# Layer 4 graph network on one core: a bound for the value range in three attention layers, another order of two chunks, and the keys of the first chunk inside the last loop

## The edit

It has three parts. In the first three layers the range of v is no longer measured: a bound 8.1 times the norm of the weight column that gives v is worked out once at the start, and the grid is made from v and that bound in one operation; the fourth layer still measures. At the end of a loop's first chunk the last two products no longer wait behind the sums of the last pair, which come after the first two masks of the second chunk; the second chunk keeps the old order. In the fourth layer `keys(0)` moves into the loop ahead of the last pair, and eight scores of the first chunk (of the blocks whose keys are then ready) and their maxima run between the steps of the second chunk's chain to its keys; the tiles of the first chunk lie rotated by eight in memory (`kept`). The numbers of the unread fills change too, and in the turn from the third to the fourth layer `features` stands ahead of `w_rows`. `part_of`, `link` and `signal` are as before; `row_parts`, `clip`, `variance` and `features` too.

```diff
         N_C = 7
+        def kept(c, k):
+            return att[c][:, (k + CB) % NB if c == 0 else k, :]
+
         def blocks(c, hh):
...
                 inverse_root(part_of(rr, c), part_of(var, c))
+            pool.wait_ge(normsq_ready, 1)
+            pool.tensor_tensor(norm[:], normsq[:], mhalf[:, 0:FIX], ALU.pow).then_inc(norm_ready, 1)
             for c in range(NCH):
...
                         square(2 * GAT - 2)
-                    if k == 14 and l == 3:
+                    if k == 13 and l == 3:
                         centred_copy(0)
...
                     w_broadcast(2 * l + 2)
-            square(2 * GAT - 1)
-            centred_copy(1)
-            kq_rows(0)
-            kq_rows(1)
-
             def stored(c, k):
                 s = NB * c + k
                 act.wait_ge(s_ready, s + 1)
-                act.activation(att[c][:, k, :], X[s % 2][:], ACT.Copy).then_inc(s_stored, 1)
+                act.activation(kept(c, k), X[s % 2][:], ACT.Copy).then_inc(s_stored, 1)
             def lower_row(c):
...
                                ACT.Copy).then_inc(y_ready, 1)
-            for k in range(NB):
+            kq_rows(0)
+            square(2 * GAT - 1)
+            stored(0, 0)
+            centred_copy(1)
+            for k in range(1, CB):
+                stored(0, k)
+            kq_rows(1)
+            for k in range(CB, NB):
                 stored(0, k)
...
             for l in range(GAT):
-                if l == 0:
-                    value_range(0)
-                else:
+                if l == 3:
                     repeat(X[0], 9)
...
                 if l:
-                    repeat(M, 12)
+                    repeat(M, 19)
                 pe.wait_ge(nv_ready, 4 * (l + 1))
...
                             mask(l, c, k + 3)
-                            sums(l, c, k + 1)
                         elif c == 0:
                             mask(l, 1, 0)
                             mask(l, 1, 1)
+                        if c == 0 or p < NB // 2 - 1:
+                            sums(l, c, k + 1)
                         if c == 0:
...
                                 centre_again(0)
-                            if p == 7:
+                            if p == 6:
                                 keys(0)
                 total(l, 1)
                 repeat(X[0], 2)
                 reciprocal_rows(l, 1)
                 if l < 2:
                     centre_old(2 * l + 3)
-                repeat(X[0], 2)
-                if l < 2:
+                    repeat(X[0], 3)
                     centre(2 * l + 3)
-                if l < 3:
                     w_rows(2 * l + 2)
-                if l < 2:
                     variances(2 * l + 3)
                     repeat(X[0], 2)
+                    features(2 * l + 3)
+                if l == 2:
+                    repeat(X[0], 12)
+                    features(2 * l + 3)
+                    w_rows(2 * l + 2)
                 if l < 3:
-                    features(2 * l + 3)
                     w_broadcast(2 * l + 2)
-                    repeat(X[0], 2)
-                    value_range(l + 1)
-            first_turn(0)
-            mlp(1)
-            repeat(X[1], 3)
-            centre_mlp(1)
-            repeat(X[1], 3)
-            variances(7)
-            centre_again(1)
-            repeat(X[1], 3)
-            keys(1)
-            first_turn(1)
-            key_rows(0)
-            key_rows(1)
-
+                    repeat(X[0], 3 if l == 2 else 7)
+                if l == 2:
+                    value_range()
             def score(s):
...
                 last.then_inc(zT_psum, 1)
-            pe.wait_ge(kT_ready, 2 * NCH)
-            pe.wait_ge(y0_ready, NCH)
-            for s in range(NB + 1):
+            key_rows(0)
+            mlp(1)
+            pe.wait_ge(kT_ready, 2)
+            score(0)
+            centre_mlp(1)
+            score(1)
+            variances(7)
+            centre_again(1)
+            score(2)
+            first_turn(0)
+            keys(1)
+            for s in range(3, CB):
                 score(s)
+            key_rows(1)
+            pe.wait_ge(y0_ready, 1)
+            first_turn(1)
+            pe.wait_ge(kT_ready, 3)
+            for s in range(CB, NB):
+                score(s)
+            pe.wait_ge(kT_ready, 4)
+            score(NB)
             for k in range(NB):
                 if k < NB - 1:
                     score(NB + k + 1)
                 if k == 0:
+                    pe.wait_ge(y0_ready, 2)
                     max_columns(0)
...
                 v = uv[par][:, :, 1]
+                if l < FIX:
+                    signal(dve.scalar_tensor_tensor(gridz[:], v.unsqueeze(2).broadcast_to([P, NB, WIN]),
+                                                    istep[:, l:l + 1], win.unsqueeze(1).broadcast_to([P, NB, WIN]),
+                                                    ALU.mult, ALU.add), grid_ready, l + 1)
+                else:
+                    value_range()
+                dve.tensor_scalar(level[:].bitcast(i16), gridz[:], 0.0, float(TOP), ALU.max,
+                                  ALU.min).then_inc(level_ready, 1)
+                if l < FIX:
+                    shares(l)
+
+            def shares(l):
+
+                v = uv[l % 2][:, :, 1]
+                dve.tensor_scalar(v8[l % 2][:], v, 1 - SLOPE, None, ALU.mult)
+                dve.tensor_scalar(v2[l % 2][:], v, SLOPE, None, ALU.mult)
+
+            def value_range():
+
+                v = uv[1][:, :, 1]
                 dve.tensor_reduce(vext[:, 0:1], v, AX.X, ALU.max)
                 dve.tensor_reduce(vext[:, 1:2], v, AX.X, ALU.min, negate=True).then_inc(vext_ready, 1)
-                dve.tensor_scalar(v8[par][:], v, 1 - SLOPE, None, ALU.mult)
-                dve.tensor_scalar(v2[par][:], v, SLOPE, None, ALU.mult)
-                if l == 0:
-                    convert(5)
-                dve.wait_ge(vrow_psum, l + 1)
+                shares(3)
+                dve.wait_ge(vrow_psum, 1)
                 link(dve.tensor_reduce(rowx[:], X[1][0:2, 0:P], AX.X, ALU.max))
                 dve.tensor_scalar(diag2[:], ident[0:2, 0:2], rowx[:], None, ALU.mult).then_inc(diag_ready, 1)
-                if l == 0:
-                    convert(6)
-                dve.wait_ge(range_psum, l + 1)
+                dve.wait_ge(range_psum, 1)
                 link(dve.tensor_copy(rng[:, 0:2], X[1][:, 0:2]))
                 link(dve.tensor_scalar(rng[:, 2:3], rng[:, 0:1], rng[:, 1:2], 1e-30, ALU.add, ALU.max))
                 link(dve.tensor_scalar(rng[:, 2:3], rng[:, 2:3], 1.0 / SPAN, None, ALU.mult))
                 link(dve.reciprocal(rng[:, 3:4], rng[:, 2:3]))
                 link(dve.tensor_scalar(vz[:], v, rng[:, 1:2], rng[:, 3:4], ALU.add, ALU.mult))
-                link(dve.tensor_tensor(gridz[:], vz[:].unsqueeze(2).broadcast_to([P, NB, WIN]),
-                                       win.unsqueeze(1).broadcast_to([P, NB, WIN]), ALU.add))
-                dve.tensor_scalar(level[:].bitcast(i16), gridz[:], 0.0, float(TOP), ALU.max,
-                                  ALU.min).then_inc(level_ready, 1)
-                dve.tensor_scalar(nv[:, 0:1], rng[:, 2:3], -1.0, None, ALU.mult)
-                dve.tensor_scalar(nv[:, 1:2], rng[:, 2:3], float(LOW * WIN), rng[:, 1:2], ALU.mult,
+                signal(dve.scalar_tensor_tensor(gridz[:], vz[:].unsqueeze(2).broadcast_to([P, NB, WIN]), -SPAN / 2,
+                                                win.unsqueeze(1).broadcast_to([P, NB, WIN]), ALU.add, ALU.add),
+                       grid_ready, 4)
+                dve.tensor_scalar(nvs[:, 3:4], rng[:, 2:3], -1.0, None, ALU.mult)
+                dve.tensor_scalar(nvb[:, 3:4], rng[:, 2:3], float(LOW * WIN + LEAN), rng[:, 1:2], ALU.mult,
                                   ALU.add).then_inc(nv_param, 1)
+
+            def weight_squares():
+
+                dve.wait_ge(prep_ready, 3)
+                dst = wt4[0:F, 0:FIX, 0, F + 1:F + 2].rearrange("p l t -> p (l t)")
+                dve.tensor_tensor(wsq[:], dst, dst, ALU.mult).then_inc(wsq_ready, 1)
+
+            def weight_norms():
+                dve.wait_ge(norm_psum, 1)
+                dve.tensor_scalar(normsq[:], X[1][:, 0:FIX], 1e-30, None, ALU.max).then_inc(normsq_ready, 1)
+
+            def value_bounds():
+
+                dve.wait_ge(norm_ready, 1)
+                link(dve.tensor_tensor(bound[:], norm[:], normsq[:], ALU.mult))
+                link(dve.tensor_scalar(bound[:], bound[:], REACH, None, ALU.mult))
+                link(dve.tensor_scalar(step[:], bound[:], 2.0 / SPAN, None, ALU.mult))
+                link(dve.reciprocal(istep[:], step[:]))
+                dve.tensor_scalar(nvs[:, 0:FIX], step[:], -1.0, None, ALU.mult)
+                signal(dve.scalar_tensor_tensor(nvb[:, 0:FIX], step[:], float(LOW * WIN + LEAN), bound[:], ALU.mult,
+                                                ALU.add), nv_param, 1)
             def top_codes(l):
```

(91 more changed lines are left out.)

## What the kernel has to compute

```python
# GAT layer: one head, adjacency 2048 x 2048
Wh = h @ W
e = leaky_relu((Wh @ a1)[:, None] + (Wh @ a2)[None, :], 0.2)
h = elu(softmax(where(adj > 0, e, -9e15), axis=1) @ Wh)
# third block: two such layers, h = 0.2 * x + 0.8 * layer, then
out = concat([x, h1, h2]) @ mlp_w + mlp_b
# fourth block
h = h - h.mean(-1); h = h / max(norm(h), 1e-12)
a = softmax((h @ w_k) @ (h @ w_q).T / sqrt(8)) * adj
a = a / a.sum(-1)
result = a @ h + (a @ a) @ h / 2 + (a^4) @ h / 6     # the powers as the loop forms them
```

## Baseline

| what | value |
|---|---|
| median of 3 runs | 678.42 us (673.24 to 678.65) |
| the profiled execution | 678.56 us, its span 676.5 us |
| busy: TensorE / VectorE / ScalarE / GpSimd | 87% / 54% / 41% / 4% |
| mean granted TensorE clock | 0.934 |
| last adjacency block lands | 52.9 us |
| the 64 level matmuls start: layer 2 / layer 4 | 155.43 us / 363.36 us |
| last row sums of layer 4 end | 452.2 us |
| first score tile starts | 480.16 us |
| first running maximum starts | 483.14 us |

### Its profile

The page is one execution under the profiler, slowest core; times in us unless marked ns, Lnnn a source line. Parts: engine busy times, 40 slices in busy tenths (PEclk is TensorE's granted clock), DMA queues, the critical chain, the costliest instruction groups (busy, mean ns, idle before and its releaser), DMA issues.

```text
span 676.5 us, 7526 instructions
## 1 busy us (share of the span) xinstructions
PE 586.6 (87%) x3167; PEld 196.9 (29%) x3167; DVE 366.5 (54%) x515; ACT 278.6 (41%) x297; POOL 29.1 (4%) x27
## 2 busy tenths in 40 slices
PE   5434999998999998999979899988679898999997
PEld 3301222343222333122234122235223231333332
DVE  2876756537656537665644675624599968100001
ACT  1564545433545432544532554432577765200000
POOL 0400000200000100000000000012000000000000
PEclk9556999999999999899997899999699998899999
DMA  9990000000000000000000000000000000000000
GB/s 361 357 360 7 1 0 1 1 0 1 1 1 0 1 1 1 0 1 1 0 1 1 0 1 1 0 1 1 0 0 1 1 0 1 1 0 1 1 0 32
DMA packets 3041, 19.33 MB, mean 29 GB/s; under 512 B 320, under 2 KB 320, under 8 KB 960
## 3 DMA queue, kind: packets, MB, share of 16 engines
q1 hardware_dynamic: 2864, 17.83, 6.7%
q10 hardware_dynamic: 144, 1.03, 0.5%
HBM read 18.33 MB, written 0.52 MB: 28 GB/s over the span
## 4 chain that ended last, share of the span: by engine, by line
PE 64%; DVE 19%; ACT 7%; issue 5%; DMA 2%; POOL 1%; POOLq 0%; DVEq 0%; ACTq 0%
PE PROD L632 14%; PE X L842 8%; PE S L644 8%; PE X L624 8%; PE PROD L842 7%; DVE X L1064 5%; DVE aB L1273 5%; ACT big L362 3%; PE X L523 2%; PE M L610 2%; PE S L857 2%; DMA big<-in_adjT 2%; DVE big L1051 1%; DVE nadj L1172 1%; POOL rr L301 1%
## 5 line engine op out<-in xcount | busy, mean ns | idle before, releaser
L362 ACT ACTIVATE big<-X,v 128x1024 f32<-128x1024 f32 x128 | 137.3, 1111 | 154.9 <-PE X L624 154.4
L1064 DVE SCALAR_TENSOR_TENSOR X<-wB,v,aB 128x1024 f32<-128x1024 f32 x128 | 161.5, 1290 | 71.2 <-ACT big L362 69.8
L632 PE MATMUL PROD<-big,Wh 128*64 128x512 f32 x512 | 130.8, 631 | 3.6 <-ACT big L362 3.4
L624 PE MATMUL X<-nadj,bigI 128*128 128x512 bf16 x256 | 73.4, 391 | 23.9 <-DVE X L1064 23.7
L644 PE MATMUL S<-big,onesf 128*32 128x512 f32 x512 | 68.2, 605 | 5.3 <-ACT big L362 5.3
L632 PEld LDWEIGHTS PROD<-big,Wh 128*64 128x64 f32 x512 | 31.2, 139 | 84.9 <-ACT big L362 45.7
L624 PEld LDWEIGHTS X<-nadj,bigI 128*128 128x128 bf16 x256 | 16.3, 97 | 102.4 <-DVE X L1064 66.3
L842 PE MATMUL PROD<-nadj,Wh 128*64 128x512 f32 x128 | 31.0, 614 | 2.9 <-ACT nadj L458 2.9
L301 POOL TENSOR_TENSOR rr<-var,mhalf 128x8 f32<-128x8 f32 x8 | 16.9, 2114 | 377.2 <-DVE var L965 377.2
L610 PE MATMUL M<-big,level 128*32 128x512 fp8e4 x256 | 19.5, 440 | 15.4 <-ACT big L401 8.6
L842 PE MATMUL PROD<-big,Wh 128*64 128x512 f32 x128 | 31.3, 606 | 0.7 <-ACT big L458 0.6
(11 more groups left out here) (254 smaller groups left out, 583.4 us busy)
## 6 DMA issues: line engine op xcount, KB each, us to landing
big<-in_adjT SPq DMA_DIRECT2D x13, 1024.0 KB, 7.9
aB<-in_adjT SPq DMA_DIRECT2D x3, 1024.0 KB, 9.1
cst<-in_cst ACTq DMA_DIRECT2D x1, 1008.5 KB, 5.6
x<-in_xT SPq DMA_DIRECT2D x1, 512.0 KB, 6.2
out<-x SPq DMA_DIRECT2D x2, 256.0 KB, 2.0
```

Source lines behind the costliest of these rows:

```text
L362: act.activation(prob[:, t % U, :], X[t % 2][:], ACT.Exp, bias=v2[l % 2][:, k:k + 1]).then_inc(p_ready, 1)
L624: last = pe.matmul(X[t % 2][:, hh * BANK:(hh + 1) * BANK], bigI[:], nadj[:, k, half_cols(c, hh)], start=False, stop=True, skip_group_check ...
L632: last = pe.matmul(PROD[c][feat(hh), :], Wh[l % 2][:, k, :], prob[:, t % U, hh * BANK:(hh + 1) * BANK], start=k == 0, stop=k == NB - 1)
L1064: dve.scalar_tensor_tensor(X[t % 2][:], wB[:, cols(c)], v8[l % 2][:, k:k + 1], aB[:, cols(c)], ALU.max, ALU.add).then_inc(x_written, 1)
```

## A guess before measuring

TensorE was taken to bound the GAT loops, a serial chain through VectorE the layer turns, VectorE the scores; 678.4 + 0.7 - 7.6 - 5.5 - 3 - 9.5 = 653.5, so 655 us, 80% between 648 and 665.

## Timing with the edit

New time over old: 0.9595, so faster.

The changed kernel takes 648.86 us (median of 4 runs, 648.5 to 650.68) against 677.36 us for the kernel before (4 runs, 673.24 to 678.65). The ratio is 0.9595, with a 95% interval of 0.9547 to 0.9642.

What follows compares the result with a forecast made beforehand.

Steps and rivals of the forecast that it cites:

- The end of layer 4 and the scores: Two maxima inside chunk two's chain, fourteen back to back behind its keys; sixteenth maximum ends near 495, 9.5 us less.
- the delay of x: Ahead of the second chunk's chain: key rows and scores on TensorE delay the mlp and x by a microsecond or two.
- The turns between chunks: Tile 14's product runs inside the first wait, the sums inside the second: 1.9 us a layer, 7.6 in four.
- The turns between layers: Grid starts right after v, so 2.8 us go at each of two turns, 5.5 in all.
- The turn to layer 4: Still measures the range; features ahead of the w rows and fewer fills should give 3 us.
- The start: Set by the adjacency's arrival; block 5 is converted some 2 us later, which may cost 0.7 us.
- The discount: Some of the gain lost to waits behind other engines' queues: the sum of 653.5 us became 655.
- The rival that a denser TensorE would be granted a lower clock in the loops: 4% lower clock costs 23 us; with half the chain's gain lost, 687 us. Slower by over 1%: 0.02.

## Looking back

### Why the prediction was right about the direction and most sizes, and short by 6 us

The main cause of the gain is that waits went out of serial stretches, while VectorE and ScalarE did the same work (VectorE 366.5 and 361.8 us busy, ScalarE 278.6 and 278.8). The largest single part is the end of layer 4 with the scores, 7.4 of the 30.0 us by which the profiled span became shorter. The 30.0 us went as follows.

**The end of layer 4 and the scores: 7.4 us, forecast 9.5.** The forecast said that VectorE's maxima would fill the chain to the second chunk's keys and run on behind it. They do. With only the eight early scores moved behind those keys, the kernel took 658.25 us beside 649.46 for the changed one, and the stretch from layer 4's last total (the matmuls that add up the row sums of its second chunk) to the second chunk's maxima 49.54 beside 42.69 us. With the old order of the whole end this stretch was 48.54 us beside 41.10, and the stretch between the two totals of layer 4 became 1.73 longer again. The forecast gave little to the keys of chunk one inside the loop, but those 1.73 us are part of the 7.4: before, 1.8 us of their matmuls stood right ahead of the last total (454.07 to 455.88).

The term came out smaller by the delay of x, the input of the second chunk's chain. The forecast allowed one or two microseconds for key rows and scores ahead of it, and from the last total to x it became 10.2 us (431.76 to 441.99) from 7.0 (455.88 to 462.84), so 3.3. About half of that is the clock: the slices from 434 to 440 us had 0.75, 0.50 and 0.90 of it. With the sums put back in their old order, a kernel whose granted clock stayed at 1.00 there needed 8.6 us from the last total to x (440.50 to 449.13), and 41.1 us for the whole stretch. So the delay is 1.7 us at full clock, as forecast, and the part is then worth 9.0 (7.3 and 1.73).

Some of it is clock on the other side too, which the forecast did not name. Before, the granted clock was 0.50 from 475.1 to 485.4 us, where the second chunk's keys are turned and the first scores made: from the first of these matmuls to the next score it was 3.97 us (476.19 to 480.16). In the changed kernel, with scores on TensorE until just ahead of this, the clock was 1.00 and it was 2.43 us (456.24 to 458.67). How the gain divides between idle time filled and clock kept is not shown.

**The turns between chunks: forecast 1.9 us a layer, and 1.8 found in three layers.** The forecast said that one product would run inside the wait for the last exponential and the sums inside the next wait. They do. With the sums put back ahead of the last products, layers 2, 3 and 4 were each 1.8 us longer (46.33 against 44.55 in layer 2). The whole kernel then took 655.56 us in a session where the kernel before took 680.79, a ratio of 0.9638 against 0.9595, whose intervals overlap; the worth is read from the stretches, and not from the whole. In layer 1 the stretch changed by 1.9, with another clock in it.

**The turns between layers: forecast 5.5 us for two, measured 5.3.** The forecast took out the time from v to the grid, as the range is no longer measured. The turn went from 14.15 to 11.49 us and from 14.11 to 11.45. With the range measured again in every layer, both are back at 14.4 and 14.3. The turn to layer 4, where features stand ahead of the w rows, gave 2.5 where 3 was forecast. Here too the changed kernel's profile had 0.50 of the clock, from 339.4 to 342.8 us; in four other profiles with the same turn at 1.00 it took 13.44 or 13.45 us and not 14.38, which would be 3.4. No run undid this part alone.

**What the sum left out: TensorE's clock at the head of layers 2 to 4.** The stretches from the start of `shift_rows`' matmuls to the first total of a layer became shorter by 3.1, 3.9 and 3.2 us, 1.8 of it each from the order of the last products. The other 1.3, 2.2 and 1.4, together 4.9, have no term in the forecast, which gave no time to the change of the unread fills from 12 to 19. Before, TensorE stood idle for 2.0 to 2.7 us ahead of the first masks, the granted clock then fell to 0.50, which is 1.2 of 2.4 GHz, and the first eight products took 3.5 to 3.7 us. With 19 fills the wait is 0.5 to 1.2 us, the clock stays at 1.00, and they take 2.1 to 2.2. This is so in all 18 cases of six profiles with 19 fills, while in five of six cases with 12 fills they took 2.8 to 3.7. With 12 fills in the changed kernel layer 3 was 2.25 us longer and layer 4 0.82; layer 2 was not longer, although the wait was 2.00 us again. So it is shown that the clock fell behind the longer waits in most cases and what that cost there; the worth of the fills for the whole time is not shown, as the ratio to the kernel before was 0.9594, as without the edit (0.9595 and 0.9591). By the Trainium skill, "TensorE: Matmul & The Clock Gate", Part 1, the gate has two levels and inactivity throttles the array. The trace agrees: clocks in these stretches are 1.00 or 0.50, or a mix where a slice holds both.

**The start: forecast 0.7 us slower, profiled 2.5 faster.** The forecast feared that the fifth block of the adjacency would be converted later (31.07 against 29.24 us) and did not see that blocks 7 to 10 are converted 2.2 us earlier. Whether that matters is not shown: with the bound, six profiles have layer 1's levels end between 53.49 and 57.68 us, and two without it at 55.99 and 55.32. The 2.5 us are within that scatter, and whether the start gains at all stays open.

**The discount.** The sum of the forecast was 653.5, and 1.5 us were put on top for waits elsewhere. So of the 6 us, 4.9 are the clock term, 3.2 the start's, 1.5 the discount; the scores and the turn to layer 4 took 2.1 and 0.5 back, and the other turns 0.6. What is left over is rounding and the difference between a profiled span and a median. The start's 3.2 may be luck, and the two places where the changed kernel's profile fell to half clock took away 2.5 us; these two nearly cancel, and what the sum mainly lacked is the clock at the head of layers 2 to 4. The rival that a denser TensorE would be granted a lower clock in the loops did not occur: from the masks of layers 2, 3 and 4 to their last totals it was 1.00 throughout, and the mean rose from 0.934 to 0.952.

### What to carry to other kernels

When an engine will be the bound of the next stage (here VectorE, with 1.25 us a maximum), look for pieces of that stage whose inputs are ready while the chain ahead is waiting, and order the tiles so that they can run there; their worth is the idle time they fill, less what their matmuls add to the chain. When the last exponential of a block is awaited, put the product that is ready into the wait and the sums into the next one. And cost a wait of TensorE twice, once for itself and once for what the matmuls behind it may take at half the clock: here that happened behind most of the waits of 2.0 to 2.7 us, and in two places of the changed kernel behind waits of 1.1 and 1.4 us.

### What the runs showed of the hardware that was not expected

- The same wait of 2.00 us on TensorE was followed by products at full speed in one kernel (2.20 us for eight) and at about half in another (3.51 us). And sixteen small matmuls behind a wait of 1.40 us took 1.71 us in the changed kernel and 1.09 in the one with the order put back. So the granted clock behind a short wait can't be told from its length alone here. The Trainium skill, "TensorE: Matmul & The Clock Gate", Part 1, says that the number of slow matmuls varies from run to run with the phase of the activity monitor; that would fit, and no run here varied the phase by itself.
- Layer 1's levels, which wait for 16 MB of adjacency to arrive, ended anywhere from 53.5 to 57.7 us in six profiles with the same code for that stretch, while stretches of 35 us and more without a wait on a transfer repeated to 0.02 us (44.55 us in layer 2 in six profiles). A stretch that waits for transfers needs many profiles before 2.5 us can be read from it.
